# The last feed-forward's second product with a stationary float32r sign matrix

**Profile.** The page is one execution under the profiler, slowest core; times in us unless marked ns, Lnnn a source line. Parts: engine busy times, 40 slices in busy tenths (PEclk is TensorE's granted clock), DMA queues, the critical chain, the costliest instruction groups (busy, mean ns, idle before and its releaser), DMA issues.

```text
span 513.1 us, 10422 instructions
## 1 busy us (share of the span) xinstructions
PE 492.3 (96%) x4170; PEld 228.3 (45%) x4170; DVE 442.9 (86%) x634; ACT 365.2 (71%) x705; POOL 78.5 (15%) x107
## 2 busy tenths in 40 slices
PE   7999999999889999999999999999999999998897
PEld 6454466765433334333333333333333333332576
DVE  5999979947989999998999999998999899921873
ACT  2817224456348888888888888888888888889421
POOL 4499800002210010002002000000000000000000
PEclk9999999999979999999999999999999999999999
DMA  8100000054300211002003003002000000000002
GB/s 212 48 3 2 6 3 2 0 210 156 126 3 14 73 43 43 2 19 68 3 3 83 3 3 83 1 2 67 20 1 3 2 2 3 2 3 0 1 20 63
DMA packets 14110, 17.97 MB, mean 35 GB/s; under 512 B 3599, under 2 KB 10174, under 8 KB 13550
## 3 DMA queue, kind: packets, MB, share of 16 engines
q1 hardware_dynamic: 13036, 16.58, 11.0%
q0 software_dynamic: 240, 0.46, 0.5%
q10 hardware_dynamic: 786, 0.27, 0.2%
HBM read 11.70 MB, written 5.24 MB: 33 GB/s over the span
## 4 chain that ended last, share of the span: by engine, by line
PE 88%; ACT 4%; DVE 3%; DMA 2%; SPq 2%; issue 1%; ACTq 0%
PE ps L1420 31%; PE ps L1475 28%; PE ps L1199 8%; PE ps L1209 7%; DVE mx L1061 3%; PE ps L1438 2%; PE ps L1221 2%; PE ps L1186 2%; PE ps L1246 1%; PE ps L1232 1%; PE ps L1395 1%; PE ps L1257 1%; ACT gate L806 1%; DMA fu_n<-in_L_attn_a_fuse_w 1%; PE ps L1459 1%
## 5 line engine op out<-in xcount | busy, mean ns | idle before, releaser
L1061 DVE TENSOR_REDUCE mx<-ps 128x1 f32<-128x1024 f32 x256 | 310.7, 1221 | 17.5 <-PE ps L1420 14.9
L1420 PE MATMUL ps<-kt,qt 62*128 62x512 f32 x512 | 186.0, 449 | 3.1 <-DVE mx L1061 2.7
L1438 PE MATMUL ps<-qt,kt 64*128 64x512 f32 x512 | 183.8, 451 | 0.1
L806 ACT ACTIVATE gate<-ps 128x512 f32<-128x512 f32 x256 | 138.3, 600 | 20.8 <-PE ps L1438 17.8
L806 ACT ACTIVATE acc<-ps 128x512 f32<-128x512 f32 x256 | 138.3, 602 | 18.5 <-PE ps L1438 13.8
L1420 PEld LDWEIGHTS ps<-kt,qt 62*128 62x128 f32 x512 | 76.3, 186 | 100.2 <-DVE mx L1061 67.2
L1475 PE MATMUL ps<-gate,val 128*32 128x256 f32 (+1 forms) x976 | 81.3, 405 | 3.8 <-ACT gate L806 3.8
L1475 PE MATMUL ps<-acc,val 128*32 128x256 f32 (+1 forms) x976 | 80.5, 402 | 0.9 <-ACT acc L806 0.9
L1438 PEld LDWEIGHTS ps<-qt,kt 64*128 64x128 f32 x512 | 75.7, 186 | 11.5 <-ACT gate L806 5.1
L1475 PEld LDWEIGHTS ps<-gate,val 128*32 128x32 f32 x976 | 19.3, 108 | 47.1 <-issue 23.8
L1475 PEld LDWEIGHTS ps<-acc,val 128*32 128x32 f32 x976 | 19.2, 108 | 45.4 <-ACT acc L806 24.1
(11 more groups left out here) (192 smaller groups left out, 415.5 us busy)
## 6 DMA issues: line engine op xcount, KB each, us to landing
qt<-q_scr SPq DMA_DIRECT2D x64, 64.0 KB
kt<-k_scr SPq DMA_DIRECT2D x32, 128.0 KB
x<-in_L_attn_a_x SPq DMA_DIRECT2D x4, 256.0 KB, 5.6
q_scr<-attn SPq DMA_DIRECT2D x4, 256.0 KB, 2.5
k_scr<-attn SPq DMA_DIRECT2D x4, 256.0 KB, 2.6
q_scr<-gate SPq DMA_DIRECT2D x4, 256.0 KB, 2.1
k_scr<-gate SPq DMA_DIRECT2D x4, 256.0 KB, 2.3
qt<-nm_s SPq DMA_DIRECT2D x64, 4.0 KB
```

Of the source, the lines that this page charges most:

```text
L806: act.activation(pexp[step % NPB][:, j, :], bank(e_bank(slot)), ACT.Exp, scale=SCALE).then_inc(e_read, 1)
L1061: dve.tensor_reduce(mx[:, item % 2, at:at + 1], pair(lo), AX.X, ALU.max).then_inc(m_read, 1)
L1420: mm = pe.matmul(bank(m_banks(M_UNIT[u])[keys]), qt[r][rows, half, jj, c * P:(c + 1) * P], kt[r][rows, jj, keys, :], start=True, stop=True)
L1438: pe.matmul(bank(e_bank(slot)), kt[r][rows, jj, s // TC, s % TC * P:(s % TC + 1) * P], qt[r][rows, half, jj, :], start=True, stop=True).th ...
```

**Timings so far.**

| | us |
|---|---|
| time, median of 3 | 515.28 (514.7 to 528.03) |
| the profiled execution, its own time | 514.88 |
| its span in the profile | 513.1 |
| TensorE busy | 492.3 (96%) |
| VectorE busy | 442.9 (86%) |
| ScalarE busy | 365.2 (71%) |
| GpSimd busy | 78.5 (15%) |
| mean granted TensorE clock | 0.993 of full |

**Computes.**

```python
x = L0_attn_a_x                                    # (2, 1024, 128), float32
x = x + attn_a(layernorm(x), ...)                  # gated mixer
x = x + ffn(layernorm(x), ...)                     # first feed-forward
x = x + attn_b(layernorm(x), ...)                  # 16 heads of 8, softmax over 1024 keys
x = x + ffn(layernorm(x), ...)                     # last feed-forward

def _bitlinear(x, w_latent):
    scale = clip(mean(abs(w_latent), axis=1, keepdims=True), 1e-05, None)
    tern = clip(round(w_latent / scale), -1.0, 1.0)
    return x @ (tern * scale).T                    # the value; the detour over w_latent cancels

def ffn(x, fast_b, w_fc, w_proj, u, v, gate):      # w_fc (512, 128), w_proj (128, 512)
    h = _bitlinear(x, w_fc) + gate * (x @ v.T @ fast_b.T @ u.T)
    r = maximum(h, 0.0)
    return _bitlinear(r * r, w_proj)
```

**Change tried.** Only the last feed-forward is changed. GpSimd makes, during the attention, the matrix `wq` of signs (-1, 0, 1) of `wp_T` in float32r. ScalarE squares what it has rectified (`square`). VectorE copies each square to float32r and subtracts the copy from the full square, which gives a second float32r part (`square_parts`); the parts lie in the buffers of the attention's queries and keys. TensorE holds a block of signs stationary and streams 512 columns of each part (`proj_parts`). The result has the 128 features on the partitions; ScalarE multiplies it by the scale of each feature on its way to SBUF (`y_out`), and TensorE transposes it back (`turn_y`). The addition and the store are as before.

```diff
--- before.py
+++ after.py
@@ -259,6 +259,10 @@
         attn = sb("attn", [P, NQ, HD, QH * BT])
 
         relu = gate_f[:, 0:NR * CH].rearrange("p (i c) -> p i c", i=NR)
+        r2_full = gate_f[:, NR * CH:2 * NR * CH].rearrange("p (i c) -> p i c", i=NR)
+        y_sb = gate_f[:, 2 * NR * CH:(2 * NR + 2) * CH].rearrange("p (i c) -> p i c", i=2)
+        r2_parts = [[t[:, :, :, :].rearrange("p a b c -> p (a b) c") for t in (qt[r], kt[r])] for r in (0, 2)]
+        wq = sb("wq", [P, KH, D], F32R)
         attn_f = attn[:, :, :, :].rearrange("p n d w -> p (n d w)")
         qk_s = [attn_f[:, 0:2 * PARTS * CH], gate_f[:, NR * CH:(NR + 2 * PARTS) * CH]]
         qk_s = [b.rearrange("p (w i c) -> p w i c", w=2, i=PARTS) for b in qk_s]
@@ -322,6 +326,8 @@
 
         m_mm, m_read, shift_high, shift_split = sem("m_mm"), sem("m_read"), sem("shift_high"), sem("shift_split")
         attn_flat, o_turned, attn_ready = sem("attn_flat"), sem("o_turned"), sem("attn_ready")
+        wq_signs, wq_ready = sem("wq_signs"), sem("wq_ready")
+        full2_ready, parts_ready, y_made, y_read = sem("full2_ready"), sem("parts_ready"), sem("y_made"), sem("y_read")
         ao_biased, stored = sem("ao_biased"), sem("stored")
 
         x_src = x_d.rearrange("b (i p) d -> p (b i) d", p=P)
@@ -544,7 +550,19 @@
             second_part(3, 1)
             quad_v(1)
             split_shift(0)
+            def signs():
+
+                pool.wait_ge(setup_ev, WP_READY)
+                w = wp_T[:, :, :].rearrange("p m d -> p (m d)")
+                pool.tensor_scalar(tern_lo[:, :], w, 0.0, None, ALU.is_gt).then_inc(wq_signs, 1)
+                pool.tensor_scalar(tern_pl[:, :], w, 0.0, None, ALU.is_lt).then_inc(wq_signs, 1)
+                pool.wait_ge(wq_signs, 2)
+                pool.tensor_tensor(wq[:, :, :].rearrange("p m d -> p (m d)"), tern_lo[:, :], tern_pl[:, :],
+                                   ALU.subtract).then_inc(wq_ready, 1)
+
             for n in range(NQ):
+                if n == 1:
+                    signs()
                 if 1 <= n and n + 1 < NQ:
                     quad_v(n + 1)
                 if n < NCH:
@@ -811,17 +829,48 @@
             stds(3, 1)
             copy_o(NQ - 1)
 
+            def square(n):
+
+                act.wait_ge(wide_read, WIDE_F2 + n + 1)
+                if n >= NR:
+                    act.wait_ge(parts_ready, n - NR + 1)
+                act.activation(r2_full[:, n % NR, :], relu[:, n % NR, :], ACT.Square).then_inc(full2_ready, 1)
+
+            def rectify_parts(c, lo=0, hi=KH):
+
+                for m in range(lo, hi):
+                    n = KH * c + m
+                    act.wait_ge(wide_mm, WIDE_F2 + n + 1)
+                    if n >= NR:
+                        act.wait_ge(full2_ready, n - NR + 1)
+                    act.activation(relu[:, n % NR, :], bank(2 + (WIDE_F2 + n) % 4), ACT.Relu).then_inc(wide_read, 1)
+                    if m > lo:
+                        square(n - 1)
+                square(KH * c + hi - 1)
+
+            def y_out(c):
+
+                act.wait_ge(y_made, c + 1)
+                if c >= 2:
+                    act.wait_ge(tok_mm, TOK_F2[c - 2] + 1)
+                act.activation(y_sb[:, c % 2, :], bank(6 + c % 2), ACT.Identity,
+                               scale=sc[:, 1, KH:KH + 1]).then_inc(y_read, 1)
+
             turn_copy(TURN_F2)
-            rectify(0, WIDE_F2, KH * NCH)
+            rectify_parts(0)
             turn_copy(TURN_F2 + 1)
-            rectify(1, WIDE_F2, KH * NCH, 0, 2)
+            rectify_parts(1, 0, 2)
             stds(3, 2)
-            rectify(1, WIDE_F2, KH * NCH, 2, KH)
+            rectify_parts(1, 2, KH)
             stds(3, 3)
+            y_out(0)
             turn_copy(TURN_F2 + 2)
-            rectify(2, WIDE_F2, KH * NCH)
+            rectify_parts(2)
             turn_copy(TURN_F2 + 3)
-            rectify(3, WIDE_F2, KH * NCH)
+            y_out(1)
+            rectify_parts(3)
+            y_out(2)
+            y_out(3)
 
 
         @block.vector
@@ -1143,18 +1192,34 @@
             flatten(3, [GQ - 1])
 
 
+            def square_parts(c, lo=0, hi=KH):
+
+                if c >= 2 and lo == 0:
+                    dve.wait_ge(y_made, c - 1)
+                for at in range(lo, hi, 2):
+                    for m in (at, at + 1):
+                        n = KH * c + m
+                        dve.wait_ge(full2_ready, n + 1)
+                        dve.tensor_copy(r2_parts[c % 2][0][:, m, :],
+                                        r2_full[:, n % NR, :]).then_inc(dve_step, 1)
+                    steps[0] += 2
+                    for m in (at, at + 1):
+                        dve.wait_ge(dve_step, steps[0] - 1 + m - at)
+                        dve.tensor_tensor(r2_parts[c % 2][1][:, m, :], r2_full[:, (KH * c + m) % NR, :],
+                                          r2_parts[c % 2][0][:, m, :].bitcast(F32), ALU.subtract).then_inc(parts_ready, 1)
+
             norm(3, 1)
-            squares(0, WIDE_F2, TOK_F2)
+            square_parts(0)
             projected(2)
-            squares(1, WIDE_F2, TOK_F2, 0, 2)
+            square_parts(1, 0, 2)
             projected(3)
             norm(3, 2)
-            squares(1, WIDE_F2, TOK_F2, 2, KH)
+            square_parts(1, 2, KH)
             norm(3, 3)
             for c in range(NCH):
                 take_tokens(TOK_F2, c)
                 if c + 2 < NCH:
-                    squares(c + 2, WIDE_F2, TOK_F2)
+                    square_parts(c + 2)
 
 
         @block.tensor
@@ -1588,20 +1653,44 @@
             turn_o(NQ - 1)
 
 
+            def proj_parts(c):
+
+                pe.wait_ge(wq_ready, 1)
+                pe.wait_ge(tok_read, TOK_F2[c] - 1)
+                for m in range(KH):
+                    pe.wait_ge(parts_ready, KH * c + m + 1)
+                    for w in range(PARTS):
+                        mm = pe.matmul(bank(6 + c % 2), wq[:, m, :], r2_parts[c % 2][w][:, m, :],
+                                       start=(m, w) == (0, 0), stop=(m, w) == (KH - 1, PARTS - 1))
+                mm.then_inc(y_made, 1)
+
+            def turn_y(c):
+
+                pe.wait_ge(y_read, c + 1)
+                for t in range(TC):
+                    mm = pe.transpose(bank(6 + c % 2)[:, t * P:(t + 1) * P], y_sb[:, c % 2, t * P:(t + 1) * P],
+                                      ident[:, :])
+                mm.then_inc(tok_mm, 1)
+
             turn_h(3, TURN_F2)
             fc(0, TURN_F2, WIDE_F2)
             turn_h(3, TURN_F2 + 1)
             project(2)
             project(3)
             fc(1, TURN_F2, WIDE_F2)
-            proj(0, KH * NCH, TOK_F2)
+            proj_parts(0)
             turn_h(3, TURN_F2 + 2)
+            turn_y(0)
             fc(2, TURN_F2, WIDE_F2)
             turn_h(3, TURN_F2 + 3)
-            proj(1, KH * NCH, TOK_F2)
-            fc(3, TURN_F2, WIDE_F2)
-            proj(2, KH * NCH, TOK_F2)
-            proj(3, KH * NCH, TOK_F2)
+            proj_parts(1)
+            fc(3, TURN_F2, WIDE_F2, 0, 2)
+            turn_y(1)
+            fc(3, TURN_F2, WIDE_F2, 2, KH)
+            proj_parts(2)
+            turn_y(2)
+            proj_parts(3)
+            turn_y(3)
 
 
 # ---- launch: one core; inputs and outputs as the reference has them ----
```

**Outcome.** Change in run time: +0.74%.

| | time, median | runs | lowest to highest |
|---|---|---|---|
| kernel before | 516.15 us | 9 | 514.47 to 528.03 |
| changed kernel | 520.3 us | 9 | 517.97 to 521.33 |

The ratio is 1.0074, with a 95% interval of 1.0048 to 1.01: slower by about 3.8 us, clear of the measurement, and within 2%. The spans of the two profiled executions are 513.1 and 518.3 us. Executions more than 1.5% above the fastest of their kernel are left out of the ratios, the 528.03 us of the table among them; one kept profile is of this kind, that of the kernel with fillers at both places (a granted clock of 0.54 from 120 to 140 us, span 525.4 us), and only its end, which lies far behind that stretch, is read.

The account below looks back on a forecast made before the run. The prediction took ScalarE to become the limit in the last feed-forward, with TensorE's saving left idle. It summed 515.3 + 3.0 (later last first product) - 0.2 (shorter end) to about 518 us, range 513.5 to 522.5.

Parts of the forecast that it names:

- base of 515.3: Starting time of the forecast sum, in us; 3.0 was added and 0.2 taken off.
- TensorE's saving of 5.3 us would turn into idle time: Last feed-forward: cheaper second products save TensorE 1.3 us a chunk, 5.3 us in all, which becomes idle time.
- The last first product would start 3 us later: Last feed-forward: turning copies behind squares and VectorE's longer work before norms of chunks 2 and 3; 3 us after 499.0.
- ScalarE would become the limit: Last feed-forward: ScalarE needs about 6.1 us a chunk, claimed to be more than TensorE's 3.6 + 1.8 + 0.9.
- From the start of the last first product to the end 11.3 us: End of the kernel: pieces from first rectify to addition and handovers total 11.3 us, against 11.5 before.
- The copy at 0.35 to 0.69 us, a square at 0.60: Last feed-forward: VectorE's copy estimated at 0.35 to 0.69 us, each ScalarE square at about 0.60 us.
- The signs on GpSimd would cost nothing: Attention: GpSimd's three operations for the signs run where it is idle and should cost nothing.

Follow-up runs that it names:

- kernel with fillers at both places: Changed kernel plus dummy TensorE products around chunk 0's start (11 and 3) and before chunk 2's transposes (14); 517.79 us, ratio 1.0026 to the kernel before.

**Why the prediction was nearly right, and where it missed.**

The prediction gave 518 us, with a range of 513.5 to 522.5 and 0.93 for a change within 2%; 520.3 us was measured. Direction and range held. It forecast 2.8 us over a base of 515.3; the runs show 3.8 us over 516.15, so of the 2.3 us missed 0.9 is the base. Of its terms one was mis-sized, one was missing, and one argument did not hold.

**Main cause of the measured time.** The change shortens TensorE's work and lengthens the chain that TensorE waits for: rectify, square, copy and subtraction, then VectorE's additions and norms of the attention's last chunks. Two costs follow. The longer chain itself is worth 1.6 us: with TensorE kept at full clock by dummy products, the tail, from the transposes of chunk 0 of the last feed-forward to the last addition, took 36.0 us against 34.4 before. And the chain leaves TensorE idle for 3.4 us before the transposes of chunk 2, after which its first product runs at half clock, 1.2 GHz; with dummy products in this stretch the profile showed it at full clock, and without them 1.3 us were lost (tails of 37.4 and 36.0 us). A third cost, a slow stretch at the first product of chunk 0, was 1.6 us in the profile of the changed kernel, but it is not the change's alone: the tail of the kernel before shows it as well in a profile taken with only the sign matrix added (36.1 in place of 34.4 us), and 16 of 31 runs of the kernel before have a lower mean clock (0.990 or less), as that profile has. The spans add up: 1.6 + 1.3 + 1.6, and 0.7 us by which the profiled execution was later already before the tail (0.6 of it at 162 us, ahead of any changed work), are the 5.2 us between 513.1 and 518.3. The ratio of the runs, 1.0074 or 3.8 us, would hold the first two in full and of the third only the difference in how often it comes: 2.9 us, and 0.8 more if it comes in every run of the changed kernel and in half of those before. That fits, but how often each stretch comes was not counted.

**TensorE's saving of 5.3 us would turn into idle time.** Mostly right. The saved instructions are as priced: eight float32r matmuls start 0.23 us apart, 1.9 us a chunk. At full clock the stretch from the first product of chunk 2 to the end became 1.0 us shorter (18.0 against 19.0 us); the rest was lost in waits.

**The last first product would start 3 us later.** Mis-sized. At full clock it starts 1.6 us later (24.5 us after the first transposes, 22.9 before); in the changed kernel, with both slow stretches, 5.2 us later (504.15 against 499.00), of which 0.7 us lie ahead of the tail. At full clock the product of chunk 2 was 2.6 us late, and TensorE, freed of work, caught up 1.1 us on the way to that of chunk 3. The direction, over ScalarE's squares and VectorE's longer work, was right: with the squares left out the tail was 2.4 us shorter, with the subtractions and their matmuls left out 2.9 us.

**ScalarE would become the limit.** Not shown, and the prediction's own sum does not give it: ScalarE's 6.1 us a chunk are no more than TensorE's 3.6 + 1.8 + 0.9 = 6.3 us. In the 3 us in which TensorE stands still before chunk 2, ScalarE is busy for 0.78 us and VectorE for 2.83. What TensorE waits for is not one engine's pace but work in series on two.

**From the start of the last first product to the end 11.3 us.** Right: 11.54 us with fillers and in the profile of the changed kernel (504.15 to 515.69), 11.48 before.

**The copy at 0.35 to 0.69 us, a square at 0.60.** Right: 0.42 and 0.63 us.

**The clock.** Missing. The prediction priced idle time on TensorE as nothing but time. The granted clock was 1.00 in the whole tail of the kernel before, and a wait of 3.4 us stood nowhere in it, so no term spoke of it. In the profile of the changed kernel it was worth 2.9 us, more than the longer chain. The two misses had opposite signs, 1.4 us too much on the start of the last first product and up to 2.9 too little on the clock. That the sum came near is in part luck.

**The signs on GpSimd would cost nothing.** Right: the kernel before with only these operations had a ratio of 1.0001 (0.9978 to 1.0025).

What stays open: why the clock falls after some idle stretches and not after others. With the squares or the second part left out, TensorE idled for 2.5 and 3.1 us at the same place and stayed at full clock in the profiles; no run changed the length of the wait alone. Nor was it tried to put the last steps of chunk 2's norm on VectorE ahead of chunk 3's addition, which might shorten the wait itself. Nor is it settled whether the change makes the slow stretch at chunk 0 more frequent; the changed kernel's nine runs, all at 0.988 or below, are too few to say.

**What to carry to other kernels.**

When work is moved off the engine that the chain of waits names, follow the chain that replaces it through the other engines up to the next thing that the relieved engine waits for; what it saves counts only where it does not wait. Here two engines' work in series in front of the norms cost 1.6 us more than 5.3 us off TensorE gave back. And idle time made on TensorE can be paid a second time, by matmuls at half clock behind it: read the granted clock of the stretch behind each new wait. A kernel whose runs fall into two groups should be compared group by group, by mean clock, before a microsecond or two is explained by the change.

**What the runs showed of the hardware that I had not expected.**

- The kernel before has two levels of time that go with the mean granted clock: in 31 runs, 514.20 to 515.63 us at 0.993 or more and 516.32 to 517.94 us at 0.990 or less. One stretch at half clock at the first product of chunk 0 cost 1.6 to 1.7 us.
- Fourteen dummy products in an idle stretch of 3.4 us kept the following product at full clock, in both profiles that have them, and did not hold up the work behind them: with and without them the transposes began 0.05 to 0.06 us after the norm.
- A float32r copy of 128 x 512 from SBUF to SBUF took 423 ns on VectorE, a subtraction of the same size 685 ns.
